# Axial attention: one block-wise turn of the time weights with DMA placement, and weight loads issued from ScalarE's queue

## The edit

VectorE turns a tile's 32 x 32 blocks in one instruction over 128 rows, into the half of `p` that time attention leaves free. SyncE then places the four sequences' rows in `ptt[t]` by four transfers of 32 rows x 1536 B, and `ptt[t]` is laid out by sequence first. TensorE waits for those transfers. SyncE's order becomes that of the common steps. ScalarE's queue issues the loads of the weights: 13 ahead of the loop over a layer's steps, and five, the next layer's, ahead of its first step of space attention.

```diff
-        ptt = [sb(f"ptt{t}", [P, HEADS, P]) for t in range(GT)]
+        ptt = [sb(f"ptt{t}", [P, TSEQ, HEADS, T]) for t in range(GT)]
...
+            def set_apart(g, t):
+                sp.wait_ge(ptc_done, g.own(t) + 1)
                 apart(sp)
...
+                    sp.wait_ge(av_mm, g.tile(t) - 1)
                 apart(sp)
+                for s in range(TSEQ):
+                    rows = slice(s * T, (s + 1) * T)
+                    sp.dma_start(ptt[t][rows, s, :, :].rearrange("p h k -> p (h k)"), pr[g.u][t][rows, HEADS * T:2 * HEADS * T])\
+                      .then_inc(s_ptt[t], 16)
+
+            def step(s):
+                if s.next and s.next.kind == "t":
+                    stage_time(s.next)
+                if s.old_t:
+                    set_apart(s.old, 1)
+                if s.now_t:
+                    set_apart(s.now, 0)
+                if s.coming:
+                    stage_space(s.coming)
...
-                    pe.wait_ge(ptt_done, g.own(t) + 1)
+                    pe.wait_ge(s_ptt[t], (g.N + 1) * (16 * TSEQ))
...
-                                mm = pe.matmul(o, vt[g.u][:, t, p, e, :], ptt[t][:, 2 * p + e, :],
+                                mm = pe.matmul(o.rearrange("p (s q) -> p s q", s=TSEQ), vt[g.u][:, t, p, e, :],
+                                               ptt[t][:, :, 2 * p + e, :],
                                                start=(e == 0), stop=(e == 1))
...
-                for s in range(TSEQ):
-                    sl = slice(s * T, (s + 1) * T)
-                    ins = dve.transpose(ptt[t][sl, :, sl], pr[g.u][t][sl, 0:HEADS * T].rearrange("p (h k) -> p h k", h=HEADS))
-                ins.then_inc(ptt_done, 1)
+                if not (g.opening and g.c == 0):
+                    dve.wait_ge(s_ptt[t], g.N * (16 * TSEQ))
+                dve.transpose(pr[g.u][t][:, HEADS * T:2 * HEADS * T], pr[g.u][t][:, 0:HEADS * T])\
+                   .then_inc(ptc_done, 1)
...
+            def load_weights(l, phase):
+                if phase == 0:
+                    act.wait_ge(x_cp["t"], l * GROUPS + GROUPS)
+                    apart(act)
+                    load_attention_weights(l)
+                    load_mlp_weights(l)
+
+            def load_next(l):
+                act.wait_ge(v_mm, l * (2 * GROUPS) + GROUPS)
+                apart(act)
...
+                    load_qkv(act, "t", l + 1, s_wt)
+
             def step(s):
+                if s.now_s and s.now.c == 0:
+                    load_next(s.now.l)
```

More of the change, by code:

```diff
@@ L103, in __init__ @@
     def __init__(self, l, i, k):
-        self.new, self.now, self.old = (self.attention(l, i, k + d) for d in (1, 0, -1))
+        self.next, self.new, self.now, self.old = (self.attention(l, i, k + d) for d in (2, 1, 0, -1))
+        self.coming = self.row(l, i, k - GROUPS + 3)
         self.proj, self.mlp, self.end = (self.row(l, i, k - GROUPS + d) for d in (2, -2, -3))
@@ L136, with layer @@
 PAIRED = 5
-def layer(eng, l, step):
+def layer(eng, l, step, before=None):
     for phase in (0, GROUPS):
+        if before:
+            before(l, phase)
         with eng.Fori(0, PAIRED) as i:
@@ L146, in layer, with all_layers @@
             step(Step(l, 0, phase + k))
-def all_layers(eng, step):
+def all_layers(eng, step, before=None):
     for k in range(-1, HEAD):
@@ L154, in all_layers @@
     with eng.Fori(0, LAYERS - 1) as l:
-        layer(eng, l, step)
-    layer(eng, LAYERS - 1, step)
+        layer(eng, l, step, before)
+    layer(eng, LAYERS - 1, step, before)
 def build(nc, x, w, out):
@@ L246, in build @@
         pn_t, pn_s = sem("time_weights_normal"), sem("space_weights_normal")
-        ptt_done = sem("time_weights_turned")
+        ptc_done = sem("time_weights_turned")
+        s_ptt = [sem(f"time_weights_{t}_apart") for t in range(GT)]
         pt_mm, pt_cp = sem("space_weights_turned"), sem("space_weights_copied")
@@ L306, in _ @@
                 sp.dma_start(h[:, j * PT:(j + 1) * PT, :], xr[:, j * PT:(j + 1) * PT, :]).then_inc(s_x[j], 16)
-            def load_time_weights(l):
-                load_qkv(sp, "t", l, s_wt)
-            load_time_weights(0)
+            load_qkv(sp, "t", 0, s_wt)
             def stage_time(g):
@@ L319, in stage_time @@
                     sp.wait_ge(wo_mm["t"], g.l * GROUPS - 1 + g.c)
+                apart(sp)
+                if g.c in (0, GPB) and not g.opening:
+                    sp.wait_ge(x_cp["t"], g.l * GROUPS + (GPB if g.c == 0 else GROUPS))
                 apart(sp)
@@ L331, in stage_space @@
                 apart(sp)
+                if g.c in (0, GPB):
+                    sp.wait_ge(o_cp, g.l * (2 * TILES) + (TILES // B if g.c == 0 else TILES))
+                apart(sp)
                 sp.dma_start(stage[g.u][0:CH, :, :], ot_all[0:CH, :, bass.ds(g.n * GTOK, GTOK)])\
                   .then_inc(s_stage[g.u], 16)
[L335 to L357, removed]
-                apart(sp)
[L359 to L364, removed]
-                apart(sp)
[L366 to L394, removed]
@@ L396, in _ @@
-            xres = xt_all[:, :, :].rearrange("p c n -> p (c n)")[:, 0:TILES * D].rearrange("p (n d) -> p n d", d=D)
+            def set_apart(g, t):
+                sp.wait_ge(ptc_done, g.own(t) + 1)
+                apart(sp)
+                if g.opening and g.c == 0:
+                    sp.wait_ge(s_const, 2)
+                else:
+                    sp.wait_ge(av_mm, g.tile(t) - 1)
+                apart(sp)
+                for s in range(TSEQ):
+                    rows = slice(s * T, (s + 1) * T)
+                    sp.dma_start(ptt[t][rows, s, :, :].rearrange("p h k -> p (h k)"), pr[g.u][t][rows, HEADS * T:2 * HEADS * T])\
+                      .then_inc(s_ptt[t], 16)
@@ L398, in _ @@
+            def step(s):
[7 more added lines that the diff above has]
+                    stage_space(s.coming)
             sp.wait_ge(x_cp["t"], GPB)
[L399 to L402, removed]
+            stage_time(Group(0, "t", 0, 0))
@@ L403, in _ @@
+            all_layers(sp, step)
             with sp.Fori(0, GROUPS) as j:
@@ L1009, in gelu, with load_attention_weights, load_mlp_weights @@
                                ACT.Gelu_apprx_tanh).then_inc(gelu_done, 1)
+            def load_attention_weights(l):
+                load_qkv(act, "s", l, s_wb)
+                for kind in "ts":
+                    act.dma_start(wo[kind][0:CH, :, :], chunks(f"Wo_{kind}", l)).then_inc(s_wb, 16)
+                    act.dma_start(wo[kind][CH:CH + 1, 0, :], w[f"bo_{kind}"][bass.ds(l, 1), :]).then_inc(s_wb, 16)
+            def load_mlp_weights(l):
+                act.dma_start(w1[0:CH, :, :], chunks("W1", l, 0, FFW)).then_inc(s_wm, 16)
+                act.dma_start(w1[CH:CH + 1, 0, :], w["b1"][bass.ds(l, 1), :]).then_inc(s_wm, 16)
+                act.dma_start(w2[:, :, :], w["W2"][bass.ds(l, 1), :, :].rearrange("o (m p) n -> p (o m) n", p=P))\
+                  .then_inc(s_wm, 16)
+                act.dma_start(b2[:, :], w["b2"][bass.ds(l, 1), :].to_broadcast([P, D])).then_inc(s_wm, 16)
+            def load_weights(l, phase):
[7 more added lines that the diff above has]
+                apart(act)
+                if isinstance(l, int) and l == LAYERS - 1:
+                    xres = xt_all[:, :, :].rearrange("p c n -> p (c n)")[:, 0:TILES * D]\
+                        .rearrange("p (n d) -> p n d", d=D)
+                    act.dma_start(xres, xr).then_inc(s_xres, 16)
+                else:
+                    load_qkv(act, "t", l + 1, s_wt)
             def step(s):
+                if s.now_s and s.now.c == 0:
+                    load_next(s.now.l)
                 if s.new_t:
@@ L1067, in _ @@
                     ln_copy("t", Group(INIT, "s", i, c))
-            all_layers(act, step)
+            all_layers(act, step, load_weights)
         @block.gpsimd
@@ L1102, in _ @@
             for t in range(GT):
-                ins = pool.memset(ptt[t][:, :, :].rearrange("p h n -> p (h n)"), 0.0)
+                ins = pool.memset(ptt[t][:, :, :, :].rearrange("p s h n -> p (s h n)"), 0.0)
             ins.then_inc(s_const, 1)
```

## The program it belongs to

```python
def block(h, p):
    x = _layer_norm(h, lts, ltb)
    h = h + _axial_attn(x, wq_t, wk_t, wv_t, wo_t, bot, 'time')
    x = _layer_norm(h, lss, lsb)
    h = h + _axial_attn(x, wq_s, wk_s, wv_s, wo_s, bos, 'space')
    x = _layer_norm(h, l2s, l2b)
    ff = jax.nn.gelu(x @ w1 + bb1) @ w2 + bb2
    return (h + ff, None)

# _axial_attn, mode 'time'; 12 heads of 16
logits = jnp.einsum('btlhd,bTlhd->blhtT', q, k) * inv_sqrt_d
w = jax.nn.softmax(logits, axis=-1)
a = jnp.einsum('blhtT,bTlhd->btlhd', w, v)
return a.reshape(b, t, l, NUM_HEADS * VALUE_SIZE) @ Wo + bo
```

## Where the time went without the edit

| | us | share of the span |
|---|---|---|
| time, median of three | 2204.52 | |
| the profiled execution: its span | 2201.7 | |
| TensorE matmuls, busy | 2062.6 | 94% |
| VectorE, busy | 1466.7 | 67% |
| ScalarE, busy | 1350.4 | 61% |
| GpSimd, busy | 712.4 | 32% |

### One profiled run, no edit

The page is one execution under the profiler, slowest core; times in us unless marked ns, Lnnn a source line. Parts: engine busy times, 40 slices in busy tenths (PEclk is TensorE's granted clock), DMA queues, the critical chain, the costliest instruction groups (busy, mean ns, idle before and its releaser), DMA issues.

```text
span 2201.7 us, 50947 instructions
## 1 busy us (share of the span) xinstructions
PE 2062.6 (94%) x17472; PEld 1621.4 (74%) x17472; DVE 1466.7 (67%) x3240; ACT 1350.4 (61%) x3014; POOL 712.4 (32%) x1189
## 2 busy tenths in 40 slices
PE   6799999999999899999999899999999986999997
PEld 3576678888766677888776668888777665787876
DVE  4799765565579966566468985656647994656552
ACT  2455767667555576766755567676755554676662
POOL 5565222222246422222235622222224641212211
PEclk8899999999999999999999999999999998999998
DMA  2110000000020000000002100000002002000100
GB/s 66 36 45 26 16 20 7 7 11 5 8 57 21 23 20 11 7 7 11 5 14 55 29 16 16 11 7 7 8 9 55 22 23 69 8 7 11 39 12 11
DMA packets 54186, 46.17 MB, mean 21 GB/s; under 512 B 6684, under 2 KB 53284, under 8 KB 54056
## 3 DMA queue, kind: packets, MB, share of 16 engines
q1 hardware_dynamic: 53864, 44.47, 7.2%
q0 software_dynamic: 192, 0.02, 0.1%
HBM read 16.16 MB, written 3.15 MB: 9 GB/s over the span
## 4 chain that ended last, share of the span: by engine, by line
PE 66%; issue 12%; POOL 11%; DVE 6%; ACT 4%; DMA 1%; POOLq 0%; DVEq 0%; ACTq 0%; SPq 0%
PE ps L592 14%; PE ps L601 12%; PE ps L521 9%; POOL kbd L1137 8%; PE ps L578 7%; PE ps L472 6%; PE ps L451 4%; PE ps L531 3%; PE ps L498 3%; PE ps L560 3%; PE ps L482 3%; POOL p L1145 2%; DVE ptt L815 1%; ACT kbd L950 1%; PE ps L419 1%
## 5 line engine op out<-in xcount | busy, mean ns | idle before, releaser
L789 DVE TENSOR_REDUCE sm<-p 128x12 f32<-128x384 f32 (+1 forms) x256 | 192.4, 751 | 441.9 <-ACT p L976 438.0
L1137 POOL TENSOR_SCALAR kbd<-k,mask 128x256 f32<-128x256 f32 x768 | 355.6, 481 | 12.3 <-ACT k L937 12.2
L592 PE MATMUL ps<-x,w 97*128 97x256 f32 (+1 forms) x1536 | 350.3, 383 | 8.3 <-ACT gt L1008 6.0
L521 PE MATMUL ps<-kbd,q 128*32 128x256 f32 (+3 forms) x3072 | 308.1, 394 | 42.0 <-POOL kbd L1137 21.7
L592 PEld LDWEIGHTS ps<-x,w 97*128 97x128 f32 (+1 forms) x1536 | 288.3, 191 | 59.9 <-ACT gt L1008 9.6
L976 ACT ACTIVATE p<-p 128x384 f32<-128x384 f32 (+1 forms) x256 | 175.2, 684 | 208.0 <-DVE p L781 206.5
L815 DVE STREAM_TRANSPOSE ptt<-p 32x384 f32<-32x384 f32 x512 | 290.9, 568 | 6.5 <-POOL p L1145 1.0
L521 PEld LDWEIGHTS ps<-kbd,q 128*32 128x32 f32 (+1 forms) x3072 | 118.0, 120 | 214.1 <-issue 163.0
L601 PE MATMUL ps<-w,gt 128*128 128x192 f32 x1536 | 266.3, 330 | 1.3 <-ACT gt L1008 0.7
L601 PEld LDWEIGHTS ps<-w,gt 128*128 128x128 f32 x1536 | 248.1, 190 | 13.6 <-ACT gt L1008 13.0
L1125 POOL TENSOR_TENSOR rstd_t<-ve_t,mhalf 128x2 f32<-128x2 f32 x64 | 44.9, 702 | 571.8 <-DVE ve_t L736 571.8
(11 more groups left out here) (93 smaller groups left out, 3467.3 us busy)
## 6 DMA issues: line engine op xcount, KB each, us to landing
stage<-xt_all SPq DMA_DIRECT2D x64, 192.0 KB, 2.6
stage<-ot_all SPq DMA_DIRECT2D x64, 192.0 KB, 2.6
w<-in_L_conv_W SPq DMA_DIRECT2D x8, 576.0 KB
h<-in_x SPq DMA_DIRECT2D x8, 384.0 KB, 7.3
xt_all<-in_x SPq DMA_DIRECT2D x1, 3072.0 KB, 15.0
out<-h SPq DMA_DIRECT2D x16, 192.0 KB, 2.0
wv_t<-in_L_conv_Wv_t SPq DMA_DIRECT2D x4, 144.0 KB, 2.5
wv_s<-in_L_conv_Wv_s SPq DMA_DIRECT2D x4, 144.0 KB
```

The lines of the kernel that those rows point to most:

```text
L521: mm = pe.matmul(o.rearrange("p (h k) -> p h k", h=heads), q[:, col:col + seq], kb[:, :, col:col + seq], start=True, stop=True)
L592: mm = pe.matmul(bank((Y0, Y1)[j % 2], m * GTOK, (m + 1) * GTOK), w1[0:rows, c, (2 * j + m) * P:(2 * j + m + 1) * P], x3[0:rows, c, :], st ...
L789: dve.tensor_reduce(sm[:, :], pr[g.u][t][:, 0:HEADS * seq].rearrange("p (h k) -> p h k", h=HEADS), AX.X, ALU.add).then_inc(sum_done, 1)
L1137: ins = pool.tensor_scalar(kbd8[g.u][:, j, :], k8[:, :], mask8[:, j:j + 1], 0.0, ALU.mult, ALU.add)
```

## Forecast, written ahead of the run

TensorE and VectorE were taken to run in step in time attention. Longer steps (10 to 15 us) plus exposed loads (16), less freed VectorE time (10), gave about +18 us: 2222 us, range 2184 to 2262.

## On the chip

Slower: a run takes 3.6% more time than it did.

The kernel with the change takes 2280.19 us (median of four runs, 2276.11 to 2292.65) beside 2203.97 us before: a ratio of 1.036, 95% interval 1.0328 to 1.0391. It is 76 us slower, where 18 us were forecast.

The account below looks back on a forecast made before the run.

Parts of the forecast that it names:

- Without the wait for the key spread a step is TensorE's own 8.1 us: Time attention: TensorE waits 0.74 us a step for GpSimd's key spread, behind VectorE's order; without it, about 8.1 us.
- The transfers make TensorE wait 0.9 us a step: Time attention, scores to product with v: turn and four transfers take about 5.1 us, TensorE's other work fills only 4.24.
- A step grows to about 9.0 us, 10 to 15 us in all: Time attention: about 9.0 us a step instead of 8.5 to 8.9, over some 13 steps in four layers.
- ScalarE's 18 issues a layer expose 4 us a layer, 16 in all: Weight loads: 18 issues at about 0.45 us are 8 us a layer, 13 in a row; 4 us a layer exposed.
- Freed VectorE time gives back 10 us in the mixed steps: Mixed steps: VectorE time freed by the shorter turn gives back perhaps 10 us.
- The stated way to a faster time: Time attention: transfers land before TensorE arrives, steps fall to 8.1 us, about 31 us off, loads cost 10; faster 0.30.

## Review

### Why the prediction was right in direction and wrong in size

The main cause of the slowdown is the way of the time weights through four DMA transfers a tile. With these transfers left out (TensorE then multiplies with zero blocks) and all the rest of the change kept, the kernel took 2142.58 us, 137.6 less than the 2280.19 of the full change. With VectorE's four turns straight into the diagonal put back in place of the one turn and its transfers, and the rest kept, it took 2192.15 us, 88 less than the full change and 9 less than the 2201.07 of the kernel before, measured beside it.

The forecast of +18 us was a sum of three terms: about 10 to 15 us for longer steps, 16 for ScalarE's loads, and 10 given back in mixed steps. All three missed, and a gain of 20.8 us that was in none of them hid part of the loss: without it the full change would be some 97 us slower (an estimate, 76 and 20.8).

- *Without the wait for the key spread a step is TensorE's own 8.1 us.* Right. With the transfers left out a step took 8.01 us, TensorE busy all through. In the full change, too, the waits for the key spread, 21.7 us in all before, are gone.
- *The transfers make TensorE wait 0.9 us a step.* Right in mechanism, mis-sized: it waits 1.50 us. From the end of the scores to the product the forecast had 5.1 us (its terms as given add up to 5.0); the trace has 5.75 (124.70 to 130.45). The fourth issue starts 1.87 us after the first, not 1.4, since the issues stand 0.62 us apart; VectorE and SyncE take 0.19 us to start, and from the fourth issue to the product 2.05 us pass. TensorE's other work fills 4.26 us, nearly the 4.24 counted. With the same bytes in a single transfer the wait was gone and the step 8.01 us, so the row of issues is what exceeds TensorE's cover.
- *A step grows to about 9.0 us, 10 to 15 us in all.* This term failed in size. In the 36 steps clear of the loads and of other stages, steady ones took 9.6 us against a mean of 8.64 before (311.0 us over 36), and four took 11.2 to 11.3 us at a mean granted clock of 0.85, a cost that the forecast put at nothing. Together +41.3 us.
- *ScalarE's 18 issues a layer expose 4 us a layer, 16 in all, because TensorE waits for ScalarE's copies.* This step failed, and in its mechanism. With the four turns put back and no transfers, ScalarE stood about as long at the 13 loads, and the steps there lost only 6.9 us in four layers; the five other loads cost nothing to be seen (first space step 13.2 us in both). With the transfers the steps at the loads lost 31.5 us, 20.0 in TensorE's waits and 11.5 in slower matmuls. About 2 MB of weights from ScalarE's queue moved while the placing transfers from SyncE's did: landing rose from 1.9 to as much as 5.7 us in the first layer, TensorE waited 5.01 us, and the next matmuls ran at a lower granted clock. With the loads cut to one row each, landing in the last layer was back at 1.9 us, where it had been up to 7.0; yet the steps at the loads got only 7 us faster in all, since ScalarE's standstill, followed by a turn and its transfers, then ended last, and the small issues held ScalarE 7.7 to 8.3 us instead of 6.2 to 7.0. With one transfer a tile the steps there still lost 26 us. So two delays lie side by side, each lengthened by the transfers; their shares stay open.
- *Freed VectorE time gives back 10 us in the mixed steps,* those that hold work of other stages. This failed too. Without the transfers the last two time steps of the layers give 17.4 us together; with them they lose 6.4: the last but one gains 7.9 and the last loses 14.3. In the last time step the product again starts 4.0 us after the turn.
- *Not foreseen:* the reload of the input, which had held VectorE for 20.93 us, is now issued earlier and costs no wait where it did. That gives 20.8 us, of which the full change returns 7.8: the last layer's first space step, where it is now issued, takes 20.95 us instead of 13.19, and the placing transfers there take up to 6.6 us to land. Without the transfers that step took 11.86 us.
- *The stated way to a faster time,* transfers that land before TensorE arrives and steps of 8.1 us, is real: with one transfer a tile, which leaves the blocks off the diagonal, the steps fell to 8.01 us and the time to 2173.34 (a single run). That it lies near the 2183 given for it is partly luck: the loads cost 26 us where 10 were counted, the 36 steady steps gave 20.5, and the 20.8 of the reload was not in the sum.

One transfer of 192 KB lands 2.1 us after its issue, while with four of 48 KB the product starts 3.92 us after the first issue (126.53 to 130.45). The Trainium skill, "DMA: Bandwidth & Descriptors", section "Rules for kernel authors", says of two transfers to disjoint partition halves: "Use one 128-partition transfer"; the runs agree, and here the price of four was the row of issues. Beside ScalarE's loads SyncE's transfers took up to 7.0 us to land in the last layer, and 1.9 to 2.3 with the loads cut to one row. The Trainium skill, same page, section "Issuing engines are not separate DMA queues", has it that transfers started by the scalar and the sync engine run on the same 16 DMA engines and interleave; the landing times agree.

The wait in the last time step of the first layer, kernel after, by the timeline:

```profile
229.13 0.57 DVE L775 STREAM_TRANSPOSE p<-p 128x384 f32<-128x384 f32 x1
...
233.72 1.10 PE L520 MATMUL ps<-ptt,vt 128*32 128x128 f32 x24 [2.78 <-DMA ptt<-p]
```

The turn ends at 229.70 and the product starts 4.02 us later, after a wait of 2.78 us.

### What to carry to other kernels

Before work is moved from an engine to DMA inside a tight step, add up the way from producer to consumer, issue by issue, and hold it against the work that the consumer has in between: here 5.75 us against 4.26. In such a row count the issues before the bytes: four transfers made a wait of 1.50 us, and one with the same bytes made none. Then ask what else moves or stands still at that time. A bulk load beside such a transfer delays it even from another queue (1.9 to as much as 7.0 us here), but taking its bytes away gave back only 7 of 31.5 us here, while the engine that issues the load went on standing still.

### What the runs showed of the hardware

- A 32 x 32 block turn over 128 rows by 384 columns takes 0.57 us, the same as over 32 rows (568 ns), so the four instructions of before took four times as long as the one.
- SyncE's issues of 48 KB transfers stand 0.55 to 0.70 us apart (median 0.63) in the full change; the landing takes a median of 1.9 us for 48 KB and 2.1 us for 192 KB, from on-chip memory to on-chip memory.
- An issue with fewer bytes is not a shorter one here: 13 weight loads of one row held ScalarE 7.7 to 8.3 us, and the full ones 6.2 to 7.0.
- After TensorE had stood for 5.01 us, its product took 1.94 us instead of 1.10, and the step's mean granted clock was 0.73. Four steady steps with a wait of about 1.5 us, usual there, also fell to a mean of 0.85, which none of the 36 steady steps did in the kernel before or in the three runs without that wait (four turns put back, one transfer a tile, no transfers). What picks those four out stays open.
